# A second up bank, other ticks, and stores of the shared output issued by ScalarE, in an attention and mixture-of-experts layer

## The diff under test

The up results alternate between banks 2 and 4, so a unit's up matmuls no longer wait for the product of the unit before but for that of two before; bank 4 is shared with the down projection, and two waits order that. SyncE no longer stores the shared output: ScalarE issues each store itself, behind its copy. The wait for the cleared rows goes from the load of expert weights, which is issued at tick 278, not 270; GpSimd clears the rows ahead of its last 16 scatters, not behind them. Routing starts at tick 20, not 16, every 35 ticks; experts start at tick 326, not 322; sums start at 637, not 629, every 15 ticks, not 17.

```diff
--- before.py
+++ after.py
@@ -861,13 +861,13 @@
     SPAN = UNITS * TICKS
     LAST = NG - 1
     WEIGHTS_AT = [TICKS * u + 7 for u in (1, 2, 3)]
-    R0, R_EVERY = 2 * TICKS, 36
+    R0, R_EVERY = 20, 35
     r_at = [None] + [R0 + R_EVERY * (g - 1) for g in range(1, NG)]
     RESIDUAL, STATS, ROOT, NORM, TRANS, PARTS_AT, LOGITS, PICKS_AT, EXPS, PLACES = 0, 5, 8, 9, 16, 24, 26, 27, 32, 36
-    E0 = r_at[LAST] + PLACES + 54
+    E0 = r_at[LAST] + PLACES + 60
     e_at = [E0 + 9 * e // 2 for e in range(NE)]
-    C0 = e_at[-1] + 24
-    C_EVERY = 17
+    C0 = e_at[-1] + 28
+    C_EVERY = 15
     c_at = [C0 + C_EVERY * g for g in range(LAST)]
     END = NG * SPAN
 
@@ -965,7 +965,7 @@
         def beside_of(g):
             return beside[(g - EARLY_SUMS) % 2]
 
-        BANK_UP, BANK_D, BANK_T, BANK_ROUTE = 2, 3, 5, 7
+        BANK_UP, BANK_D, BANK_T, BANK_ROUTE = [2, 4], 3, 5, 7
         BANK_X, BANK_GU, BANK_Y = 5, 6, 7
         logit_ps = ps[:, BANK_ROUTE, 0:GT * NE].rearrange("p (t e) -> p t e", e=NE)
         place_ps = ps[:, BANK_ROUTE, GT * NE:2 * GT * NE].rearrange("p (t e) -> p t e", e=NE)
@@ -1090,17 +1090,12 @@
                     sp.dma_start(hT_dram[r], hT_r[:].rearrange("p h k c -> p (h k c)").bitcast(F32)).then_inc(hT_out, DMA)
                     if r < LAST:
                         load_norm(r + 1)
-                if g < LAST and u >= HC and j == TICKS - 1:
-                    t = u - HC
-                    sp.wait_ge(out_done, g * GT + t + 1)
-                    sp.dma_start((acc_v if g < EARLY_SUMS else sh_v)[g, t], out[:, t % 2, :]).then_inc(stored[t % 2], DMA)
-                if k == r_at[LAST] + PLACES + 2:
+                if k == r_at[LAST] + PLACES + 12:
 
                     sp.wait_ge(x1_out, LAST * DMA)
                     sp.wait_ge(hT_out, LAST * DMA)
                     sp.wait_ge(partsT_ready, NG)
                     sp.wait_ge(route_ready, NG)
-                    sp.wait_ge(cleared, XG)
                     for e in range(SLOTS):
                         load_weights(e)
                 for e in expert_at(k, 5):
@@ -1114,7 +1109,7 @@
                     load_acc(1)
                     load_acc(2)
                 for c in range(AS, NG):
-                    if k == max(C0 + C_EVERY * (c - 1) + 3, SPAN * (c + 1) if c < LAST else 0):
+                    if k == max(C0 + C_EVERY * (c - 1) + 1, SPAN * (c + 1) if c < LAST else 0):
                         load_acc(c)
                 if g == LAST and u > HC and j == TICKS - 1:
                     store_last(u - HC - 1)
@@ -1161,12 +1156,13 @@
                 if (u, j) == (HC, 0):
                     load_hT(g + 1)
                 for r in group_at(k, PLACES + 5):
+                    if r == LAST:
+                        pool.wait_ge(h2_out, LAST * DMA)
+                        pool.wait_ge(hT_psum, NG * GT)
+                        for s in range(XG):
+                            pool.memset(xg[s], 0.0).then_inc(cleared, 1)
                     scatter(r)
 
-            pool.wait_ge(h2_out, LAST * DMA)
-            pool.wait_ge(hT_psum, NG * GT)
-            for s in range(XG):
-                pool.memset(xg[s], 0.0).then_inc(cleared, 1)
             pool.wait_ge(scattered, NG * PICKS * DMA)
             pool.dma_start(tok_tab[:].rearrange("p e b -> p (e b)"), tok_dram.rearrange("(c e) b -> c (e b)", c=CAP)
                            ).then_inc(table, DMA)
@@ -1252,14 +1248,16 @@
                 up, kc = divmod(j, KC)
                 s, at = divmod(hc * P, HS)
                 f = slice(at, at + P)
-                bank = BANK_UP if up else hc % 2
+                bank = BANK_UP[hc % 2] if up else hc % 2
                 w_hi, w_lo = gu_parts[2 * s + up]
                 if g and hc == 0 and j == 0:
                     pe.wait_ge(hT_in, g * DMA)
                 if g == 0 and hc == LATE and j == 0:
                     pe.wait_ge(raw_lo, 1)
-                if kc == 0 and n >= (1 if up else 2):
-                    pe.wait_ge(prod_done, n if up else n - 1)
+                if kc == 0 and n >= 2:
+                    pe.wait_ge(prod_done, n - 1)
+                if j == KC and hc == 1 and g:
+                    pe.wait_ge(out_done, g * GT)
                 last = mm3(pe, ps[:, bank, :], w_hi[:, kc, f], w_lo[:, kc, f], hT[:, 0, kc, :], hT[:, 1, kc, :],
                            kc == 0, kc == KC - 1)
                 if kc == KC - 1:
@@ -1271,6 +1269,8 @@
                     pe.wait_ge(raw_lo, len(PARTS))
                 if hc == 0 and g < LAST and n >= 2:
                     pe.wait_ge(out_done, n - 1)
+                if hc == 0 and t == 1:
+                    pe.wait_ge(prod_done, (g + 1) * HC)
                 if hc == 0 and g == LAST and t < 2:
                     pe.wait_ge(out_done, LAST * GT)
                 if hc == 0 and g == LAST and t == 2:
@@ -1394,6 +1394,8 @@
                 if n >= 2:
                     act.wait_ge(stored[t % 2], n // 2 * DMA)
                 act.copy(out[:, t % 2, :], ps[:, bank_d(g, t), :]).then_inc(out_done, 1)
+                act.wait_ge(out_done, n + 1)
+                act.dma_start((acc_v if g < EARLY_SUMS else sh_v)[g, t], out[:, t % 2, :]).then_inc(stored[t % 2], DMA)
 
             def gate_e(e):
                 act.wait_ge(e_ready, e + 1)
@@ -1504,7 +1506,7 @@
                 n = g * HC + hc
                 dve.wait_ge(gu_ready, 2 * n + 2)
                 dve.wait_ge(silu_done, n + 1)
-                dve.tensor_tensor(prod[:, hc % 2, :], ps[:, BANK_UP, :], silu[:, hc % 2, :], ALU.mult
+                dve.tensor_tensor(prod[:, hc % 2, :], ps[:, BANK_UP[hc % 2], :], silu[:, hc % 2, :], ALU.mult
                                   ).then_inc(prod_done, 1)
                 dve.wait_ge(a_hi_done, n + 1)
                 dve.tensor_tensor(aT_lo[:, hc, :], prod[:, hc % 2, :], aT_hi[:, hc, :].bitcast(F32), ALU.subtract
```

## The computation

```python
x = L0_attn_x                                    # (4, 1024, 512) f32, 4096 tokens
x = x + _layernorm(attention(_layernorm(x)))     # 16 heads, causal, l2-normed q, k, v
x = x + _layernorm(ffn(_layernorm(x)))

def ffn(x):                                      # E 64, K 4, H 128, CAP 128, S 2, HS 512
    flat = x.reshape(N, Dx)
    logits = flat @ Wr + router_bias
    scores = softmax(logits)
    topk_scores, topk_idx = top_k(scores, K); topk_scores /= topk_scores.sum(-1, keepdims=True)
    oh = one_hot(topk_idx.reshape(-1), E)
    pos = (cumsum(oh, axis=0) * oh).sum(-1) - 1;  valid = pos < CAP
    xb = zeros((E, CAP, Dx)).at[eid, pos].set(flat[tok], mode='drop')
    yb = (silu(xb @ Wg) * (xb @ Wu)) @ Wd        # per expert
    out = zeros((N, Dx)).at[tok].add(yb[eid, pos] * (w * valid)[:, None])
    hs = silu(flat @ Sg) * (flat @ Su)           # per shared expert s
    return out + sum_s(hs @ Sd)
```

## Baseline

| quantity | value |
|---|---|
| median of 3 runs | 1830.09 us (1827.7 to 1831.56) |
| profiled execution, its own time / span | 1838.34 us / 1836.3 us |
| TensorE busy (share of span) | 1641.5 us (89%) |
| VectorE / ScalarE / GpSimd busy | 919.3 (50%) / 828.3 (45%) / 551.7 (30%) |
| mean granted TensorE clock | 0.95 |
| chain that ended last: additions `acc<-y,tok_tab` | 18% of the span |
| VectorE's product waits for the load `acc<-acc` | 11.6 us, once |

### Profiler output for the unedited kernel

One profiled execution on the slowest core, in us unless ns is written; L12 is line 12 of the kernel. 1 busy time (PEld: TensorE's weight loads), 2 busy tenths in 40 slices (PEclk: granted clock), 3 DMA queues, 4 the chain that ended last, 5 costly groups with the idle time before them and its releaser, 6 DMA issues. The chain is left out here.

```text
span 1836.3 us, 26542 instructions
## 1 busy us (share of the span) xinstructions
PE 1641.5 (89%) x8992; PEld 1113.4 (61%) x8992; DVE 919.3 (50%) x2064; ACT 828.3 (45%) x1008; POOL 551.7 (30%) x813
## 2 busy tenths in 40 slices
PE   5989999799997999979958989894999999999887
PEld 4753357533574335743336777773888888887665
DVE  5865339753497535954546776650212212212345
ACT  2557745677455774567733242321222222222343
POOL 0004420044100441016414354353334434433100
PEclk8989999999998999989978999997999999999999
DMA  6010000200002000022133657433698887785595
GB/s 229 1 47 1 0 1 1 92 1 0 2 1 92 1 0 1 12 81 69 46 141 134 243 176 274 171 137 110 171 259 212 207 258 195 205 264 113 162 274 126
DMA packets 97309, 206.96 MB, mean 113 GB/s; under 512 B 13248, under 2 KB 13376, under 8 KB 95409
## 3 DMA queue, kind: packets, MB, share of 16 engines
q1 hardware_dynamic: 74032, 152.29, 24.1%
q0 software_dynamic: 23168, 53.22, 13.5%
HBM read 130.25 MB, written 77.79 MB: 113 GB/s over the span
## 5 line engine op out<-in xcount | busy, mean ns | idle before, releaser
L333 POOL TENSOR_TENSOR probs<-probs,tri 128x128 f32<-128x128 f32 x512 | 228.7, 471 | 696.7 <-ACT probs L510 694.8
L510 ACT ACTIVATE probs<-ps_att,tau_sb 128x1024 f32<-128x1024 f32 (+1 forms) x320 | 339.0, 1116 | 118.5 <-PE ps_att L420 117.9
L445 PE MATMUL ps_att<-probs,v_now 128*33 128x512 f32 (+3 forms) x1536 | 284.9, 500 | 0.5
L69 PE MATMUL ps_ffn<-hT_now,weights 128*128 128x512 f32 x384 | 173.2, 451 | 37.8 <-DVE prod_sh L1507 36.3
L750 DVE COPY sums<-ps_att 33x512 f32<-33x512 f32 x128 | 87.9, 687 | 236.2 <-PE ps_att L445 234.2
L420 PE MATMUL ps_att<-qT,kT 128*128 (+4 forms) x768 | 167.9, 340 | 29.8 <-ACT probs L510 24.7
L1142 POOL DMA_INDIRECT tok<-pair,cell x128 | 132.4, 1034 | 157.6 <-DVE cell L1564 121.0
L445 PEld LDWEIGHTS ps_att<-probs,v_now 128*33 128x33 f32 x1536 | 77.3, 112 | 156.7 <-issue 128.3
L69 PE MATMUL ps_att<-weights,hT_hi 128*128 128x512 f32 x384 | 164.4, 428 | 8.3 <-issue 6.1
L1185 POOL DMA_INDIRECT acc<-y,tok_tab x64 | 101.5, 1586 | 211.7 <-DMA acc<-y,tok_tab 164.5
L420 PEld LDWEIGHTS ps_att<-qT,kT 128*128 (+1 forms) x768 | 62.7, 99 | 163.5 <-issue 105.4
(11 more groups left out here) (184 smaller groups left out, 2881.1 us busy)
## 6 DMA issues: line engine op xcount, KB each, us to landing
w_gu<-in_L_ffn_Wg SPq DMA_DIRECT2D x64, 256.0 KB, 3.0
w_gu<-in_L_ffn_Wu SPq DMA_DIRECT2D x64, 256.0 KB, 3.5
w_d<-in_L_ffn_Wd SPq DMA_DIRECT2D x64, 256.0 KB, 4.8
hT<-hT_route SPq DMA_DIRECT2D x7, 2048.0 KB, 7.5
hT_now<-hT POOLq DMA_DIRECT2D x7, 2048.0 KB, 11.9
xb<-in_L_attn_x SPq DMA_DIRECT2D x4, 2048.0 KB, 8.6
norm<-att SPq DMA_DIRECT2D x16, 512.0 KB, 2.8
h_sh<-norm SPq DMA_DIRECT2D x8, 1024.0 KB, 7.5
```

The costliest lines, as they stand in the source:

```text
L69: pe.matmul(out, l_hi, r_hi, start=first, stop=False, skip_group_check=True)
L333: last = pool.tensor_tensor(block_at, block_at, tri[:], ALU.mult)
L445: last = pe.matmul(ps[s * ODD:s * ODD + VW, BANK_SUM + f, col:col + n * P], v_now[:, slot, s, kb, :], probs[:, (2 * g + s) % GROUPS, at:at ...
L510: act.activation(probs[:, i % GROUPS, 0:width], ps[:, (i % 2) * GB:(i % 2 + 1) * GB, :].rearrange("p a b -> p (a b)")[:, 0:width], ACT.Exp ...
```

## A guess before measuring

The prediction took TensorE to set the pace in the second half, from about 966 us. Its terms, 30 + 13 + 5 - 2 = 46 us, taken from 1830 us, gave 1784 us, range 1768 to 1804.

## On the chip

The edit saved 0.84% of the run time.

| quantity | before | after |
|---|---|---|
| median of 12 runs | 1832.68 us (1827.7 to 1838.94) | 1819.97 us (1803.29 to 1825.06) |
| ratio after / before, 95% interval | | 0.9916 [0.9889, 0.9942] |
| profiled execution's own time / span | 1838.34 / 1836.3 us | 1813.47 / 1811.7 us |

The medians differ by 12.7 us; 46 us were forecast. The ratio stands for 15.4 us of 1832.68, a little more than the medians show, and agrees with the means of the two sets of runs. So what follows divides up 24.6 us of span, about twice the typical gain.

The account below looks back on a forecast made before the run.

Parts of the forecast that it names:

- the hold: Around 1220 us, TensorE stands still while SyncE's wait for cleared rows holds shared-output stores; all 30 us expected back.
- the second up bank: TensorE's other product waits before 1300 us, 19.6 us in seven pieces; running a unit ahead takes back 13 us.
- the tail: Final sums, 15.9 us of waits: later start and bank save about 5 us, sums every 15 ticks give 2 back.
- the closer routing ticks: Routing every 35 ticks, not 36; the forecast sum has no term for it.
- my chain: In the hold: SyncE's stop delays stores, ScalarE waits up to 34.3 us, VectorE lacks rounded product, TensorE waits 24.6 us.
- head start: With a second up bank TensorE runs eight ticks ahead, about 5.4 us, longer than most of its product waits.
- The way to the other side: Additions and closer sums saturate DMA, VectorE waits in every sum, 46 us return in the tail: 1836 us; slower 0.03.

## Review

### Why the forecast of 46 us became 13

The forecast added 30 us for the hold, 13 for the second up bank and 3 net in the tail, and put the closer routing ticks at nothing. The main cause of the miss is the routing stage: instead of 13 us less it took 13.7 us more in the profiled pair (266.1 us against 252.5). The bank only moved TensorE's waits there, and the routing interval of 35 ticks lengthened the stage. By the ratios, as an estimate: the hold was forecast at 30 us and its removal alone took 20.7 us off the time; bank and tail were forecast at 16 us and added about 2 with the interval of before (22.7 us in all by 0.9876, the middle of two kernels); the closer interval took some 7 back. That leaves the measured 15.4.

**The hold: right in its mechanism, and the gain that the runs confirm.** I had forecast that TensorE gets back 30 us where SyncE's wait for the cleared rows had held the stores of the shared output. The stretch from the end of group 2 to the product of unit 3 of group 3 fell from 74.2 to 45.0 us (221 and 215 matmuls). With the bank and every tick put back, so that only the queue part was left (no wait for the cleared rows, the clearing ahead of the last scatters, stores issued by ScalarE), it fell to 46.6 us for the same 221 matmuls, 27.6 us less, and the kernel took 0.9887 of the time before [0.9858, 0.9916], 20.7 us of 1832.7. That is 9 us short of the forecast for this term, though no less than the whole change gained (0.9916; the intervals overlap). With the stores back on SyncE but the wait for the cleared rows gone, the stretch took 44.97 us: SyncE's stop was the cause, not who issues the stores. Both of these kernels also clear the rows ahead of the last scatters, so whether dropping the wait or moving the clearing released the queue is not separated. One link of my chain was misread: VectorE did not lack a rounded product. ScalarE's copy, held by the store, kept back its next silu, and VectorE's product waited 40.5 us for that silu. The Trainium skill (DMA: Bandwidth & Descriptors, Issuing engines are not separate DMA queues) says that DMAs from scalar, sync or gpsimd engines run on the same 16 DMA engines, and that another issuer saves only the time of issuing. The trace agrees: the issue takes 0.33 us on either engine, and the ratio is 0.9904 [0.9875, 0.9934] with SyncE's stores and 0.9916 [0.9889, 0.9942] with ScalarE's.

**The second up bank: this step failed.** I compared its head start of about 5.4 us with the waits for products and took back 13 us of 19.6. I did not ask what TensorE meets next. It meets the routing transposes in its own program order, and these need the rows that VectorE has just normalised. The waits for products fell from 19.5 to 2.2 us, those for the rows rose from 2.8 to 20.0. With the old ticks in both, a second bank took 6 us out of routing and hold and the tail gave them back: 0.9882 with it, 0.9887 without. With the new ticks the ratio was 0.9916 with it and 0.9917 without.

**The routing interval of 35 ticks: a cost that the sum left out, and the likely reason why the change gains less than its queue part.** With the routing interval put back from 35 to 36 ticks (experts still at tick 326), the stage from 955 us up to the end of group 2 took 252.1 us with the routing's start also back at tick 16, and 252.7 with the start left at 20. With 35 it took 266.1 in the changed kernel, 265.3 with the up results in one bank again, and 258.9 with the stores back on SyncE. The ratios with 36 are 0.9873 [0.985, 0.9895] and 0.9879 [0.9856, 0.9903], against 0.9916 [0.9889, 0.9942]: about 0.4% or 7 to 8 us of the time. The intervals just overlap, but all four kernels with 36 ticks (0.9873 to 0.9887) lie below all three with 35 ticks (0.9904 to 0.9917). To the product of unit 3 of group 3 the changed kernel needs 311.1 us and the one with start 16 and interval 36 298.7. Of the 12.4 us, 7.1 are idle time of TensorE (33.5 against 26.4) and 5.3 are matmuls at a lower clock (277.6 us busy against 272.3, both 1299 matmuls).

**The clock.** After the 24.64 us idle of the kernel before, matmuls start 0.43 us apart; in the changed kernel at 1240 us, without a gap before, 0.22 to 0.23. In the timeline of the kernel before, then of the one after:

```profile
1271.89 0.63 PE L71 MATMUL ps_ffn<-hT_now,weights 128*128 128x512 f32 x1
1272.32 0.63 PE L69 MATMUL ps_ffn<-hT_now,weights 128*128 128x512 f32 x1
```

```profile
1240.02 0.39 PE L69 MATMUL ps_ffn<-d_hi,aT_hi 128*128 128x512 f32 x1
1240.25 0.39 PE L70 MATMUL ps_ffn<-d_lo,aT_hi 128*128 128x512 f32 x1
```

These are the two levels, 1.2 and 2.4 GHz. The Trainium skill (TensorE: Matmul & The Clock Gate, Wait — 56ns, not 53.3ns?) gives 426.7 and 215.7 ns between starts of 512 columns; the trace agrees to within 0.015 us. So the hold cost 24.6 us idle and 3.0 us more behind it: the same 221 matmuls took 49.5 us busy with the hold and 46.6 without. Short waits do this only in part: behind a wait of 4.12 us that ended at 981 us (queue part alone) the starts were 0.43 us apart, behind one of 2.68 us that ended at 1071 us (changed kernel) 0.23.

**The tail: about right in size, for no good reason.** I forecast 3 us net and the pair of profiles shows 1.4. TensorE's waits for products fell there from 15.9 to 10.3 us, but those for VectorE's low part of the product rose from 0.9 to 5.3. And the tail gives back what comes early: with start 16 and interval 36 TensorE reached it 14.5 us sooner, the last addition to `acc` went out only 9.5 us sooner, VectorE waited 17.3 us instead of 6.9 for the load of `acc` behind it, and the tail took 140.7 us instead of 129.6. My sum had added every gain ahead of it in full.

**Sizes.** My base was 1830 us, the median of three executions; the hold was read from an execution of 1838.34 us, and the median of 12 before is 1832.68. The pair of profiles shows 24.9 us, the medians 12.7, and the changed kernel's own runs span 22 us. The traces do not tell where these 12 us between the pairs lie, nor whether the hold of a typical execution is as long as in the only one that was profiled; a start that varies between 955.2 and 960.8 us is part of it. The expert stage is shorter in all seven kernels without the hold (413.3 to 414.9 us, 417.9 before), so its 4.6 us may not be chance; what shortens it was not tested. The way to the other side said that closer sums saturate DMA and VectorE waits for loads in every sum. VectorE did wait for the load of `acc` with the product behind it, but once in each execution that shows it, behind the last addition, and the DMA share of the tail was 0.73 before and 0.75 after, not full.

Why 35 ticks are slower is shown by the waits only in part. Waits for the normalised rows are 20.0 us in seven with 35 ticks and 12.6 in four with 36 and the same start, which is the whole difference in idle time; but with start 16 and interval 36 they are 19.0, and the other waits are smaller there. That the routing loop itself sets the pace (32 to 38 us, 35.1 in the mean, between two residuals of the kernel before) and a closer schedule asks for more than it gives is argued; no run made the loop shorter.

### What to carry to other kernels

A wait in the queue of an engine that issues DMAs for several consumers holds all of them: look first for waits that the next issue doesn't need, and move or drop these before moving the transfers. Before a second buffer is credited with the waits that it removes, look up the next thing that the same engine waits for in its program order; if that is a loop through a load and another engine, the wait only moves. A gain ahead of a stage that waits for something else is not added in full: here the final sums wait for the last addition, which did not come as much earlier as TensorE did. Test each tick constant alone, since here the routing interval took back about a third of the gain that the kernel has without it (0.9916 against about 0.9876).

### What was not expected of the hardware

Without any change to the work, one load of 1 MB of norm rows took 17.5 us in the changed kernel and 9.7 to 12.3 us for all seven in the kernel with start 16 and interval 36. The same load, the third, took 16.7 us with one bank and the new ticks, and 14.0 us with SyncE's stores and the new ticks. In its stretch of 1044 to 1056 us the DMA share was 0.96 to 1.12, but it was 0.95 to 1.04 from 1032 to 1052 us in the kernel with start 16 too, where that load landed in 10.1 us, so the cause stays open. The 64 one-by-one additions to `acc` took 405 us from the first issue to the last (1281.5 to 1686.2) in the changed kernel, and 410 us when the same TensorE work started 14.6 us earlier. The share of GpSimd's idle time before them that ended with TensorE's transposes rose from 21.1 to 46.5 us there, and the share that ended with the landing of the addition before fell from 173.0 to 146.5.
